# A two-layer gated cross-attention and mixture-of-experts kernel on 8 cores: selection of tokens by two levels of counts, weights folded into keys and router

**Profile.** The page is one execution under the profiler, slowest core; times in us unless marked ns, Lnnn a source line. Parts: engine busy times, 40 slices in busy tenths (PEclk is TensorE's granted clock), DMA queues, the critical chain, the costliest instruction groups (busy, mean ns, idle before and its releaser), DMA issues. The chain is left out here.

```text
span 168.4 us, 2012 instructions; the slowest of 8 cores (163.6 to 168.4 us)
## 1 busy us (share of the span) xinstructions
PE 129.0 (77%) x583; PEld 82.1 (49%) x583; DVE 110.5 (66%) x343; ACT 73.4 (44%) x161; POOL 37.2 (22%) x52
## 2 busy tenths in 40 slices
PE   4903858997699799768999604999977674788994
PEld 1303423644455664356755503677643542666683
DVE  4138984469868889999876979899663304533221
ACT  3400201344173866754566996969712040352000
POOL 1106089059920039103000063000030002000000
PEclk9999975599999999999699965558998589555557
DMA  4999649940000000000000000000000000000001
GB/s 79 231 295 267 183 131 200 307 169 0 4 0 0 0 0 4 0 4 0 0 4 0 0 0 0 0 2 0 2 2 4 0 0 0 0 0 0 4 0 31
DMA packets 7482, 8.10 MB, mean 48 GB/s; under 512 B 454, under 2 KB 6670, under 8 KB 7439
## 3 DMA queue, kind: packets, MB, share of 16 engines
q1 hardware_dynamic: 6271, 6.41, 13.8%
q0 software_dynamic: 672, 1.29, 3.6%
q10 hardware_dynamic: 528, 0.26, 0.7%
HBM read 7.83 MB, written 0.13 MB: 47 GB/s over the span
## 5 line engine op out<-in xcount | busy, mean ns | idle before, releaser
L615 ACT ACTIVATE unread_a<-TAB,npv 128x512 bf16<-128x512 f32 x34 | 24.0, 708 | 0.2
L1209 DVE TENSOR_SCALAR_CACHE_REDUCE unread_d<-TAB,pv 128x512 bf16<-128x512 f32 x30 | 20.6, 737 | 0.7 <-ACT TAB L607 0.7
L650 PE MATMUL bank<-W,XN 128*128 128x128 f32 x36 | 8.4, 352 | 15.0 <-DVE XN L379 15.0
L528 ACT ACTIVATE XT<-bank 128x512 f32<-128x512 f32 (+1 forms) x10 | 5.5, 551 | 29.8 <-PE bank L650 29.8
L428 POOL TENSOR_SCALAR vare<-mv 128x4 f32<-128x4 f32 (+1 forms) x10 | 2.3, 235 | 73.1 <-DVE mv L974 73.1
L550 ACT ACTIVATE PT<-bank 128x512 f32<-128x512 f32 (+1 forms) x20 | 11.1, 555 | 15.2 <-PE bank L720 8.5
L650 PEld LDWEIGHTS bank<-W,XN 128*128 128x128 f32 x36 | 5.5, 165 | 20.0 <-issue 11.4
L838 PE MATMUL bank<-idle 128*128 128x512 bf16 x40 | 12.7, 462 | 3.2 <-DVE mv L974 2.1
L789 PE MATMUL bank<-wdn,MID 128*128 128x256 f32 (+1 forms) x48 | 15.0, 473 | 0.0
L379 DVE TENSOR_SCALAR XN<-X,mv,rstd 128x128 f32<-128x128 f32 x36 | 12.3, 405 | 4.0 <-issue 3.6
L997 DVE TENSOR_REDUCE mx<-bank 128x16 f32<-128x512 f32 x18 | 12.0, 684 | 1.9 <-PE bank L691 1.9
(11 more groups left out here) (168 smaller groups left out, 277.5 us busy)
## 6 DMA issues: line engine op xcount, KB each, us to landing
wdn<-in_w_down SPq DMA_DIRECT2D x2, 512.0 KB
W<-in_weights SPq DMA_DIRECT2D x1, 974.0 KB, 13.6
X<-in_x SPq DMA_DIRECT2D x3, 256.0 KB, 10.7
TAB<-in_w_up SPq DMA_DIRECT2D x1, 682.0 KB, 9.1
wup_hi<-in_w_up POOLq DMA_DIRECT2D x1, 682.0 KB, 12.6
wup_hi<-in_w_up POOLq DMA_DIRECT2D x1, 576.0 KB, 14.5
wup<-in_w_up SPq DMA_DIRECT2D x1, 576.0 KB, 9.7
wdn<-in_w_dn SPq DMA_DIRECT2D x1, 576.0 KB, 11.4
```

The lines of the kernel that those rows point to most:

```text
L615: act.activation(unread_a[:, n % UNREAD, :], TAB[:, S * b:S * b + S], ACT.Sign, bias=npv[:, a:a + 1], scale=BELOW_ONE, accum_out=ranks[:, ...
L650: ins = pe.transpose(bank[TP][:, 128 * j:128 * j + 128], XN[:, n % DEPTH, j, :], ident)
L1209: dve.tensor_scalar(unread_d[:, n % UNREAD, :], TAB[:, S * b:S * b + S], pv[:, s:s + 1], None, ALU.is_gt, ALU.add, accum_out=ranks[:, b, s ...
```

**Old kernel.**

| | us |
|---|---|
| time of the kernel, median of 2 runs | 170.72 (170.65 to 170.79) |
| profiled execution, its own time | 170.38 |
| its span (slowest core) | 168.4 |
| spans of the 8 cores | 163.6 to 168.4 |
| PE busy | 129.0 (77%) |
| DVE busy | 110.5 (66%) |
| ACT busy | 73.4 (44%) |
| POOL busy | 37.2 (22%) |

**Task.**

```python
# x: 4 x 512 x 128; ctx: 4 x 32 x 128; 16 heads of 8; float32
x = x + tanh(g_xattn[0]) * attention0(layernorm(x), ctx)          # mask over 32 keys
xf = layernorm(x).reshape(2048, 128)
Sm = softmax(xf @ Wr + br)                                        # 8 experts
G, idx = top_k(Sm.T, 256)                                         # each expert takes its 256 best of the 2048 tokens
mid = silu(xf[idx] @ W_up[group] + b_up)                          # 4 groups of 2 experts share W_up, F = 341
y = zeros_like(xf).at[idx].add(G * (mid @ W_down + b_down))
x = x + tanh(g_ffn[0]) * y
x = x + tanh(g_xattn[1]) * attention1(layernorm(x), ctx, mask)    # layernorm(x) asks, ctx answers
# 2 shared experts and 16 routed ones of width 64, exact gelu, each token takes its 4 best
x = x + tanh(g_ffn[1]) * experts1(layernorm(x))
```

**Patch.** Four things are redone. (1) Layer normalisation's centring and the query weights are folded into the keys: the score product takes the normalised rows directly, against KW = keys times query weights, as one fp32 product and one mask product. There is no query product for any batch. (2) The output projection adds x and the bias in its own accumulation, and eight further columns give the router's logits from the same product, scaled afterwards by the reciprocal deviation; the second normalisation and its transposes are done for own tokens alone. (3) The selection ranks the 256 own tokens among themselves by 16 comparisons of 256 elements (own_beats) whose results are summed on TensorE, picks per expert every sixteenth rank, counts the other tokens against it in four segments, then picks the exact rank in the sixteen found and counts again: 8 counts in place of 64. (4) Layer 1 works its two tiles of 128 tokens in separate banks, the reciprocal deviations come from ScalarE (Ln, Exp) and no longer from GpSimd, and up products of both layers are one fp32 product instead of three fp32r ones. In ORDER, UP0 and DN stand behind the last batch's attention and router; before they were put between the batches. The diff, cut to its core (the orders of the other engines, the memory and the semaphores are left out):

```diff
@@ ORDER["tensor"] @@
-        KW:0:0 K:0:0 KW:1:0 LN:0:0 V:0:0 Q:0:0 SM:0:0 V:1:0 SM:1:0 SM:2:0 SM:3:0 LN:0:1 Q:0:1 NT:0:0 ST:0:0
-        SM:0:1 K:1:0 PV:0:0 LN:0:2 SM:1:1 SM:2:1 SM:3:1 O:0:0 NT:0:1 Q:0:2 ST:0:1 LN:1:0 SM:0:2 R0:0:0 LN:0:3
-        PV:0:1 SM:1:2 SM:2:2 SM:3:2 UP0:0:0 TT:0:0 UP0:1:0 UP0:2:0 O:0:1 UP0:3:0 NT:0:2 UP0:4:0 TU:0:0 Q:0:3
-        ST:0:2 PV:0:2 SM:0:3 SM:1:3 UP0:5:0 LN:1:1 UP0:6:0 O:0:2 UP0:7:0 UP0:8:0 UP0:9:0 SM:2:3 R0:0:1 UP0:10:0
-        UP0:11:0 SM:3:3 LN:1:2 R0:0:2 NT:0:3 ST:0:3 TT:0:1 PV:0:3 DN:0:0 TT:0:2 O:0:3 DN:1:0 DN:2:0 LN:1:3
-        R0:0:3 DN:3:0 TT:0:3 DN:4:0 DN:5:0 DN:6:0 KW:2:0 DN:7:0 KW:3:0 SE:0:0 KW:4:0 BD:1:0 KW:5:0 KW:6:0 LN:2:0
-        Q:1:0 SM:4:0 SM:5:0 NT:1:0 ST:1:0 PV:1:0 O:1:0 KW:7:0 LN:3:0 R1:0:0 UP1:0:0 UP1:1:0 TG:0:0 SG:0:0 SG:1:0
-        UP1:2:0 SG:2:0 SG:3:0 DN1:1:0 SG:4:0 DN1:2:0 SG:5:0 DN1:0:0 SG:6:0 DN1:4:0 SG:7:0 DN1:8:0 DN1:5:0
-        DN1:6:0 DN1:7:0 DN1:3:0""",
+        ID:0:6 WQ:0:0 K:0:0 LN:0:0 WR:0:0 KW:0:0 SM:0:0 SM:1:0 SM:2:0 LN:0:1 SM:3:0 V:0:0 NT:0:0 ST:0:0 SM:0:1
+        PV:0:0 SM:1:1 WR:1:0 SM:2:1 LN:0:2 SM:3:1 O:0:0 SM:0:2 NT:0:1 SM:1:2 ST:0:1 SM:2:2 LN:0:3 PV:0:1
+        PR:0:0 SM:3:2 SM:0:3 PR:1:0 SM:1:3 NT:0:2 ST:0:2 SM:2:3 SM:3:3 PR:2:0 PV:0:2 O:0:1 NT:0:3 ST:0:3
+        PR:3:0 PV:0:3 O:0:2 RK:0:0 O:0:3 LN:1:0 UP0:0:0 UP0:1:0 RT:0:0 TT:0:0 V:1:0 K:1:0 WQ:1:0 TT:0:1
+        UP0:2:0 UP0:3:0 DN:0:0 UP0:4:0 UP0:5:0 TT:0:2 UP0:6:0 UP0:7:0 DN:4:0 UP0:8:0 UP0:9:0 TT:0:3 UP0:10:0
+        UP0:11:0 DN:1:0 F1:0:0 DN:2:0 KW:1:0 DN:6:0 DN:5:0 F2:0:0 DN:3:0 DN:7:0 Z:0:0 Z:1:0 LN:2:0 SM:4:0
+        LN:2:1 SM:4:1 NT:1:0 ST:1:0 NT:1:1 ST:1:1 PV:1:0 PV:1:1 O:1:0 O:1:1 LN:3:0 LN:3:1 R1:0:0 R1:0:1
+        UP1:0:0 UP1:1:0 UP1:8:0 UP1:3:0 TG:0:0 UP1:4:0 UP1:5:0 SG:3:0 SG:4:0 UP1:6:0 UP1:7:0 DN1:8:0 SG:0:0
+        SG:5:0 DN1:3:0 DN1:4:0 SG:1:0 SG:6:0 UP1:2:0 DN1:5:0 SG:2:0 DN1:6:0 DN1:1:0 SG:7:0 DN1:2:0 DN1:0:0
+        DN1:7:0""",
     "scalar": """
...
+            def keys_by_weights(layer):
+                is_read(pe, TP, "WQ", layer)
+                if layer == 0:
+                    pe.wait_ge(kh_done, 1)
+                    for c in range(NC):
+                        k, r = (ST0, ST1, SM0, SM1)[c], slice(32 * c, 32 * c + 32)
+                        may_fill(pe, k, "KW", 0)
+                        fill(k)(pe.matmul(bank[k][:], WQA[r, 0, :], KH[0][r, :], start=True, stop=True,
+                                          tile_position=(32 * c, 0)))
+                    return
+                pe.wait_ge(kh1_done, 1)
+                may_fill(pe, PQ, "KW", 1)
+                fill(PQ)(pe.matmul(bank[PQ][:], WQA[:, 1, :], KH[1][:], start=True, stop=True))
...
+            def scores(b):
+                if b == 0:
+                    for k in (ST0, ST1, SM0, SM1):
+                        is_read(pe, k, "KW", 0)
+                is_read(pe, TP, "LN", 0, b)
                 for c in range(NC):
                     k = ST0 + c % 2
+                    may_fill(pe, k, "ST", 0, b, c)
                     r = slice(128 * c, 128 * c + 128)
+                    pe.matmul(bank[k][:], KW[:, b, r], XT[:, b % DEPTH, :], start=True, stop=False)
                     if c == 0:
+                        is_read(pe, TP, "NT", 0, b)
+                    fill(k)(pe.matmul(bank[k][:], w16("shift_rows")[:, r], shift[0][:, b, :], start=False, stop=True))
...
+            def project(b):
+                if b == 0:
+                    pe.wait_ge(wo_done, 1)
+                    is_read(pe, PQ, "WR", 1)
+                pe.wait_ge(xb_done, b + 1)
+                for k, tiles in ((PQ, (0, 1)), (SU, (2, 3))):
+                    may_fill(pe, k, "O", 0, b)
+                    for i, j in enumerate(tiles):
+                        o, t = bank[k][:, XW * i:XW * i + XW], slice(128 * j, 128 * j + 128)
+                        pe.matmul(o, XBT[:, S * b + 128 * j:S * b + 128 * j + 128], w("ident", E0), start=True, stop=False)
+                        if k == PQ and i == 0:
+                            is_read(pe, PV, "PV", 0, b)
+                        ins = pe.matmul(o, AT[:, b % 2, t], w("wo0", E0), start=False, stop=True)
+                    fill(k)(ins)
...
+            def own_ranks():
+                may_fill(pe, TP, "RK")
+                band = w16("band")
+                for e in range(E0):
+                    for j in range(OT):
+                        pe.wait_ge(beats_done, OT * e + j + 1)
+                        ins = pe.matmul(bank[TP][:, 0:OWN], band[:, 112 - 16 * e:240 - 16 * e], beats[:, e, j, :],
+                                        start=(e + j == 0), stop=(e == E0 - 1 and j == OT - 1))
+                fill(TP)(ins)
...
-                hi, lo = wup_hi[:, g, f0:f0 + fn], wup_lo[:, g, f0:f0 + fn]
-                o = bank[k][0:fn, 0:OWN]
-                pe.matmul(o, hi, XT_hi[:], start=True, stop=False)
-                pe.matmul(o, lo, XT_hi[:], start=False, stop=False)
-                fill(k)(pe.matmul(o, hi, XT_lo[:], start=False, stop=True))
+                    is_read(pe, TP, "LN", 1, 0)
+                    pe.wait_ge(up_in, 32)
+                fill(k)(pe.matmul(bank[k][0:fn, 0:OWN], wup[:, g, f0:f0 + fn], XT1[:, 0, :], start=True, stop=True))
...
+            def sum_gated(t):
+                k = SCORE1[t]
+                may_fill(pe, k, "Z", t)
+                pe.wait_ge(x1_done, 1)
+                pe.matmul(bank[k][:, 0:D], ident, X1[:, t, :], start=True, stop=False)
+                for e in range(E0 // 2):
+                    if e == E0 // 2 - 1:
+                        is_read(pe, DOWN_BANKS[t][0], "DN", t, 0)
                     else:
+                        pe.wait_ge(gated_done[t], e + 1)
+                    pe.matmul(bank[k][:, 0:D], ident, GO[:, t, e, :], start=False, stop=False)
+                is_read(pe, DOWN_BANKS[t][1], "DN", t, 1)
+                fill(k)(pe.matmul(bank[k][:, 0:D], ident, acc[:, t, :], start=False, stop=True))
...
+            def own_beats(u):
+                is_read(dve, PQ, "PR", u)
+                if u == 0:
+                    dve.wait_ge(w_in[CHOICE], 16)
+                ties = w16("tie_break").rearrange("p (j t) -> p j t", j=OT)
+                for e in (2 * u, 2 * u + 1):
+                    for j in range(OT):
+                        dve.scalar_tensor_tensor(beats[:, e, j, :], PRW[:, e, :], P0[:, j, e:e + 1], ties[:, j, :],
+                                                 ALU.subtract, ALU.is_lt).then_inc(beats_done, 1)
+            def pick(part):
+                if part == 0:
+                    is_read(dve, TP, "RK")
+                    is_read(dve, PQ, "TT", 0)
+                    target = w("sel_cols")[:, 0:1]
                 else:
+                    is_full(dve, PQ, "F1")
+                    dve.tensor_tensor(room[:, 4:5], bank[PQ][:, 0:1], w("sel_cols")[:, 1:2], ALU.add)\
+                        .then_inc(read_out[PQ], 1)
+                    is_read(dve, PQ, "F1")
+                    target = room[:, 4:5]
+                link(dve.scalar_tensor_tensor(picked[:], RK[:], target, TAB[:, 0:OWN], ALU.is_equal, ALU.mult,
+                                              accum_out=cut[:, part:part + 1]))
+                link(dve.tensor_scalar(cuts[:, part, :], w("seg_factor"), cut[:, part:part + 1], None, ALU.mult))
+            counts = [0]
+            def count_segment(part, k):
+                t0, t1 = SEGMENTS[k]
+                if counts[0] >= UNREAD:
+                    dve.wait_ge(counted_seg, counts[0] + 1 - UNREAD)
+                if k:
+                    is_read(dve, PQ, "TT", k)
+                dve.tensor_scalar(unread[:, counts[0] % UNREAD, 0:t1 - t0], TAB[:, t0:t1], cuts[:, part, k:k + 1], None,
+                                  ALU.is_gt, ALU.add, accum_out=beaten[:, part, k:k + 1]).then_inc(counted_seg, 1)
+                counts[0] += 1
...
+            def gates0():
+                is_full(dve, ST1, "F1")
+                is_read(dve, TP, "RT")
+                link(dve.tensor_tensor(sel[:], RT[:], spread(bank[ST1][:, 0:E0], 1, OT), ALU.is_lt))
+                dve.tensor_tensor(G0[:], sel[:], PG[:], ALU.mult).then_inc(read_out[ST1], 1)
+                is_read(dve, ST1, "F1")
```

More of the change, by code:

```diff
@@ L66 @@
 NW = _at
[L67 to L71, removed]
+BITS16 = ("mask_rows", "shift_rows", "ident16", "max_rows", "gate_rows", "expert", "same_expert", "band", "tie_break")
+W_PARTS = [W_COLS[_n][0] for _n in ("ident", "mask_rows", "wo0", "wk1", "tie_break")] + [NW]
+EARLY, MASKING, PROJECT, LAYER1, CHOICE = range(5)
+DEPTH = 2
@@ L181, in bank_uses @@
         elif name == "UP1":
-            for c in thirds(a):
-                use(ST0 + c % 2, name, c)
+            use(ST0 + a % 2, name, a)
         elif name == "SG":
[L185 to L188, removed]
-    return uses
-def thirds(part):
-    return range(CH1 // 3 * part, CH1 // 3 * part + CH1 // 3)
+            use(PV + a % 2, name, a)
+    return uses
 def spread(ap, axis, n):
@@ new lines, in build @@
```

(42 more changed lines are left out.)

1423 lines of the change are left out of this document (720 added, 703 removed).

**After the run.** New time over old: 0.764, so faster.

In runs on the same chip, one after the other, the new kernel takes 130.93 us (median of 11, 130.31 to 134.06) and the old one 171.95 us (median of 10, 169.9 to 174.64). The ratio, formed from the fast runs alone while the medians are over all, is 0.764, with a 95% interval of 0.761 to 0.768: 41 us less, where the forecast was 147 us with a range of 138 to 157. The slowest core's span went from 168.4 to 128.7 us.

The account below looks back on a forecast made before the run. The prediction saw three stretches, bound by VectorE, then the 64 counts on VectorE and ScalarE, then one chain through layer 1. Its sum was 170.7 - 11 - 9 - 4 = 147 us, range 138 to 157 us.

Parts of the forecast that it names:

- Until 93 us the last batch's projection waits on a VectorE that is rarely idle: First stretch, to the last projection: VectorE holds up that projection; relieving it gains 11 us, ending it at 82 us.
- What VectorE would lose: First stretch: counts 8 us, normalisations about 5, low query parts and bias sums some 6; comparisons and key copies add about 10.
- The twelve counts put there at 8 us: First stretch: VectorE loses about twelve counts done there, at 0.67 us each, 8 us.
- From there to 119.6 us the 64 counts set the pace: Second stretch, from 93 us: counts, 44.6 us of work on VectorE and ScalarE, set the pace; change gains 9 us.
- The down products fit underneath: Second stretch, old kernel: the down products are hidden beneath the 64 counts on VectorE and ScalarE.
- the held-back products as the price: Second stretch, new kernel: 24 down products at about 0.46 us and twelve up products lie bare; both sides about 18 to 20 us.
- The way named for an end on the other side: Held-back products and chained counts run serially, 20 us more, first stretch unshortened: about 171 us; within 2% had chance 0.04.
- The rest, 4 us forecast: Third stretch, layer 0's sum to the end: one chain through layer 1; query step, cheaper deviations and overlapping tiles net 4 us.
- The query step: Third stretch, layer 1: the query product with its two ScalarE and VectorE steps goes, about 2 us less.
- The fp32 up products: Third stretch: fp32 up products at the lower clock give back about 2 us.

**Why the prediction was wrong in size.**

The forecast was 147 us: 11 us gained up to the last projection, 9 from there to layer 0's sum, 4 in the rest. The direction was right. The time was 130.9 us, 41.0 less than before, and the parts were 22.0, 6.2 and 11.5 us of span.

**The main cause of the outcome.** In-order queues that waited for one another lost those waits together with the work in them. Over the whole span TensorE's busy time fell from 129.0 to 108.7 us and the time in which it stood from 39.4 to 20.0 us: half of the 39.7 us of span is waits. Behind the last projection these waits were coupled, so that no single part shows the gain: with 55 of the 64 counts left out of the old kernel that stretch lost 2.9 us, with the second normalisation of the other batches left out 2.2 us, with both 12.6 us (medians of the eight cores), and the time fell by 2.8, 7.3 and 15.0 us. With a query product put back into the new kernel it took 17.1 us more (an upper bound, as its order was not rewritten), and with the up products put back between the batches 8 us more. These were measured in different kernels, so they are no terms of one sum.

**"Until 93 us the last batch's projection waits on a VectorE that is rarely idle."** This step failed, and with it the largest term (11 us forecast, 22.0 measured). The old kernel's row of that projection names no wait for VectorE (0.35 us, "issue"). From the first score block on, TensorE was busy 62.4 of 72.3 us and stood for VectorE 5.2. The term was added up from VectorE's work alone; that TensorE loses queries and up products was said, but had no size. TensorE lost 10.0 us of work and 8.7 us of standing there, and the first score block came 3.4 us earlier. Three fp32r score products per block had taken 24.8 us, the one fp32 product takes 16.9; the up products had taken 11.2 and moved away. What VectorE would lose was mis-sized as well: 9 us net by the forecast, 18.3 measured (57.7 to 39.4 us busy). The twelve counts put there at 8 us were eight, 5.7 us.

The runs show which parts were worth little. In the traces of the eight cores the last projection ended at 91.9 us (median), at 90.8 without the 55 counts, at 87.9 without the second normalisation of other tokens, at 86.7 without both, and at 70.0 in the new kernel. A wait of VectorE's queue for the transfer of layer 1's mask, up to 5.6 us and on some cores only, decides which core is the slowest: with that work moved back the latest core came 3.2 us earlier, the median 0.6 later. So 5.2 of the 21.9 us are the counts and the normalisation, and 16.7 are the rest. The up products put back cost 10.7 us up to that projection, and the query product put back 13.1, of which 3.8 are one wait that this variant brought in by its order. How the 16.7 us divide between the folded keys, the folded router, the bias sums, the moved up products and the rewritten order is open. So is the share of GpSimd, whose work there fell from 27.0 to 6.0 us: no run took that away alone.

**"From there to 119.6 us the 64 counts set the pace."** This failed as well, though the term that stood on it was near (9 us forecast, 6.2 measured), which is partly luck. Of the 44.6 us of counts 37.2 fell into that stretch. The row of the selection named a count of ScalarE as the last to arrive at the selection, and that was true, but by little. A second chain ended almost with it: TensorE stood 7.16 us at the last batch's second normalisation with down products queued behind, and then worked at a granted clock of 0.50. The stretch took 30.85 us, 27.35 without the counts, 28.4 without the normalisation and 18.1 without both (slowest cores). Each chain hid what removing the other would give. The new kernel does not come down to 18.1: with the twelve up products put elsewhere its stretch still took 23.2 us, which has the two chained levels of counts in it.

**"The down products fit underneath", and the held-back products as the price.** Right for the new kernel. Its TensorE works 22.9 of 24.65 us behind the last projection, beside VectorE's chain; with the up products early the stretch was 23.2 us and the batches 10.7 us longer, 8 us worse in all. The way named for an end on the other side, products and counts one after the other, was seen in other kernels: in the old one, up and down products held back cost 11.5 us, and in the new one with 56 dummy counts the time was 24 us more. It needs the long counts, and they were gone.

**The rest, 4 us forecast and 11.5 measured.** Here the mechanisms named were right and a size was missing: the clock, which the sum had only as a loss of 2 us for fp32 up products. Layer 1's attention took 17.05 us at a granted clock of 0.80 on the slowest core before and 10.50 at 1.00 after. At equal clock, 1.00, it took 14.8 us on four cores of the old kernel and 10.7 on five cores of the new one: 4.1 us are the change itself, and 2.1 of the slowest core's are the clock. Idle products added to the old attention brought it to 1.00 and 14.9 us on all eight cores, but the time, at a ratio of 0.985, had an interval that holds 1. The query step was put at 2 us; put back into the new kernel it made the rest 4.0 us longer (33.1 to 37.1), with the attention at a clock of 0.70 and not 1.00. The fp32 up products did cost more, as forecast: a 128x256 one takes 1.03 us at half clock (2.07 for two), and three fp32r ones 0.64.

Yet the last stretch fell by 3.5 us, since on the slowest core the granted clock came back to 1.00 at 122 us, whereas it was 0.50 from 143 to 165 us before. The cores bear this out. From the first up product to the last down product the old kernel took 20.6 us at 0.50 on five cores and 19.3 at 0.56 on three, the new one 14.3 at 0.79 to 16.9 at 0.65. Carried on by the old kernel's own step, an estimate for it at 0.65 is 17.5 us, so most of the gain there is the clock. The last lines of PE's timeline, before and after:

```profile
161.32 4.63 PE L896 MATMUL bank<-wdn,HG 128*128 128x128 f32 x20
```

```profile
124.53 1.60 PE L942 MATMUL bank<-wdn,PT 128*128 128x128 f32 x12
```

That is 0.23 us per record before and 0.13 after, the same product of 128x128. What brought the clock back earlier was not taken apart.

**What to carry to other kernels.**

The row that ends a wait names the last arrival and not how far behind the second one was; follow both queues back before pricing what removing one of them gives, and when two chains end together, price them together (2.9 and 2.2 us of the stretch alone, 12.6 together). A busy share of 80% is not a limit: ask who waits for that engine, and size what each engine loses. Read more than the slowest core: a wait that only some cores have decides which one it is, and comparing two slowest cores then shows that wait and not the change (92.6 and 88.8 us, with medians of 86.7 and 87.3). Cores that run the same work at different granted clocks tell what the clock costs (14.8 and 16.9 us). Whether to hold work back depends on who is full: up and down products held back cost 11.5 us where TensorE had waits in the first stretch and a bare queue in the second, and up products held back gained 8 us where the first stretch was TensorE's alone and a VectorE chain lay beside the second.

**What the runs showed of the hardware.**

- VectorE was held up by GpSimd. One of four equal XN tiles took 2728 ns (the others some 333) and ended at about 102.5 us, just behind a 2.66 us GpSimd instruction that ended at 102.36. In the first batch a 128x128 sum of two tiles in memory took 2.96 us beside a 3.10 us GpSimd instruction, its neighbour of the same size with one operand in the bank 0.29 us:

```profile
35.47 0.29 DVE L1136 TENSOR_TENSOR VB<-bank,W 128x128 f32<-128x128 f32 x1
35.79 2.96 DVE L1140 TENSOR_TENSOR VB<-VB,W 128x128 f32<-128x128 f32 x1
35.50 3.10 POOL L482 TENSOR_TENSOR wup_lo<-TAB,wup_hi 128x1364 fp32r<-128x1364 f32 x1 [6.02 <-DMA wup_hi<-in_w_up]
```

  The Trainium skill, "SBUF — State Buffer", section "Who interferes with whom", says that these two engines share one pair of ports, that a VectorE instruction with two inputs in SBUF contends with a GpSimd one that reads SBUF, and that the later one is blocked until the first is done. By that rule the sum would end right behind GpSimd's instruction; it ended at 38.75 us and that one at 38.60, so this trace agrees. No run here took the GpSimd instructions away alone, so their share of the time is not measured.

- Behind the last projection the granted clock fell after TensorE's long waits. With waits of 7.16, 4.42 and 6.81 us (before, without counts, without the normalisation) its mean over the stretch was 0.72, 0.75 and 0.76 on the slowest core: it was 0.50, the level of 1.2 GHz, for a time, and 1.00, the level of 2.4 GHz, for the rest. The Trainium skill, "TensorE: Matmul & The Clock Gate", section "HAM oscillation — how this bites in real kernels", says that long waits between bursts of products bring the slow level back; these three traces agree. So a wait is paid twice: six down-product records behind it took 2.91 us, where twelve had taken 2.76 at the full level. A short wait does not settle it. With one of 1.94 us on every core (without both) the mean was 1.00 on six of eight cores and 0.91 and 0.83 on the other two; with layer 1's mask and values moved back, and the same wait, it was 0.91 on six of eight. The 0.91 cost 1.7 us: 19.4 us for the stretch and not 17.7.

- Extra instructions put among an engine's in-order work reach an engine that has none of them. With 34 counts of some 0.7 us on ScalarE (24 us) and 22 on VectorE (14.5 us) a stretch of 24.65 us grew to 52.1. TensorE stood four times, for 3.4 to 5.6 us each, for Silu results queued behind counts; in all it stood 17.7 us more, and was busy 9.8 us more at a granted clock of 0.71 and not 1.00, with the same products.
